# Second attention: the causal mask for the row maxima added on VectorE inside the maximum

## What was changed

The products with `maskS` go. At the start a tile `wall` is written, zeros in 896 columns and the mask of one diagonal block in the last 128, so that its last `keys` columns are the mask of a piece. In the causal attention, VectorE adds these columns to the piece and takes the maximum in one `tensor_tensor_reduce`, which also writes the sum as bf16 to `junk`, a view of `xnT` that is not read in this part of the stage. Ahead of each it increments a semaphore, `seen`, for which nothing waits. The full attention keeps its plain maximum.

```diff
@@ class Stage
             self.pool_step = new("pool_step")
+            if self.kind == "attn1":
+                self.seen = new("seen")
@@ build
+        wall = sb("wall", [P, N])
+        junk = xnT[:].bitcast(BF16)[:, 0:(NKT + 1) * NKT // 2 * P]
@@ head_max
                 for c in range(0, keys, BLK):
                     w = min(BLK, keys - c)
-                    diag = s.causal and c + w == keys
                     mm = in_columns(bank + c // BLK, 0, w, qs[0:KM, slot, q * P:(q + 1) * P], ks[0:KM, slot, c:c + w],
-                                    True, not diag)
-                    if diag:
-                        mm = in_columns(bank + c // BLK, w - P, w, ident_bf, maskS, False, True)
+                                    True, True)
                 return mm
@@ vector
             link(v.tensor_copy(cbf[:], consts[:, 0:4 * P]))
+            v.memset(wall[:, 0:N - P], 0.0)
+            link(v.tensor_copy(wall[:, N - P:N], consts[:, 2 * P:3 * P]))
@@ row_max
-                    wide = ps[:, bank:bank + 2, :].rearrange("p b c -> p (b c)")[:, 0:s.pieces.keys[q]]
+                    keys = s.pieces.keys[q]
+                    wide = ps[:, bank:bank + 2, :].rearrange("p b c -> p (b c)")[:, 0:keys]
+                    if s.causal:
+                        dve.sem_inc(s.seen, 1)
+                        c = q * (q + 1) // 2 * P
+                        return v.tensor_tensor_reduce(out=junk[:, c:c + keys], in0=wide, in1=wall[:, N - keys:N],
+                                                      scale=1.0, scalar=NEG, op0=ALU.add, op1=ALU.max,
+                                                      accum_out=rowmax[:, (r + 2) % RING, q:q + 1])
                     return v.tensor_reduce(rowmax[:, (r + 2) % RING, q:q + 1], wide, AX.X, ALU.max)
```

## The program it belongs to

```python
x = x + 0.5 * _L0_ffn_ref(...)      # mixture of experts
x = x + _L0_attn_ref(...)           # full attention
x = x + 0.5 * _L0_ffn_ref(...)
x = x + 0.5 * _L1_ffn_ref(...)
x = x + _L1_attn_ref(...)           # causal attention, the one that is changed
x = x + 0.5 * _L1_ffn_ref(...)

def _L1_attn_ref(...):
    scores = einsum('bqhd,bkhd->bhqk', Q, K) / sqrt(D_K)
    causal = tril(ones((Sx, Sx), dtype=bool))
    scores = where(causal, scores, -inf)
    attn = softmax(scores, axis=-1)
    out = einsum('bhqk,bkhd->bqhd', attn, V).reshape(Bx, Sx, N_HEADS * D_K)
    return out @ W_o
```

## Where the time went without the edit

| | before |
|---|---|
| time, median of 3 runs | 2640.47 us (2640.15 to 2642.09) |
| time of the profiled execution | 2643.21 us |
| its span in the profile | 2641.4 us |
| PE busy | 2078.5 us (79%) |
| DVE busy | 1601.7 us (61%) |
| ACT busy | 1365.0 us (52%) |
| POOL busy | 732.7 us (28%) |
| mean granted TensorE clock | 0.891 |

### One profiled run, no edit

The page is one execution under the profiler, slowest core; times in us unless marked ns, Lnnn a source line. Parts: engine busy times, 40 slices in busy tenths (PEclk is TensorE's granted clock), DMA queues, the critical chain, the costliest instruction groups (busy, mean ns, idle before and its releaser), DMA issues.

```text
span 2641.4 us, 78739 instructions
## 1 busy us (share of the span) xinstructions
PE 2078.5 (79%) x32776; PEld 1438.0 (54%) x32776; DVE 1601.7 (61%) x2912; ACT 1365.0 (52%) x3028; POOL 732.7 (28%) x884
## 2 busy tenths in 40 slices
PE   1688347999999999974876148738999999993883
PEld 0577323555555555542765047714777777772773
DVE  6300498888888888866001950066777777758003
ACT  1433243777777777763432322233666666663221
POOL 0477421000000000001776137711111111100773
PEclk9799777999999999996998569965999999996997
DMA  3355512111111111102555313233111111101224
GB/s 100 120 168 169 126 48 74 33 32 32 31 33 33 33 33 31 32 6 80 184 165 146 82 28 83 68 85 98 44 45 44 45 45 45 45 24 48 74 76 121
DMA packets 146568, 185.61 MB, mean 70 GB/s; under 512 B 38433, under 2 KB 104897, under 8 KB 146113
## 3 DMA queue, kind: packets, MB, share of 16 engines
q1 hardware_dynamic: 127808, 143.14, 18.2%
q0 software_dynamic: 18432, 37.79, 5.4%
HBM read 133.66 MB, written 41.94 MB: 66 GB/s over the span
## 4 chain that ended last, share of the span: by engine, by line
PE 55%; DVE 16%; POOL 16%; issue 7%; DMA 4%; SPq 1%; ACT 1%; POOLq 0%; DVEq 0%; ACTq 0%
PE ps L807 32%; PE ps L885 14%; POOL results L954 8%; POOL work L945 7%; PE ps L714 2%; PE ps L726 2%; DMA work<-tokens_in,token_of 2%; DVE sums L1062 1%; DVE xnT L1185 1%; DVE x L1251 1%; PE ps L828 1%; DVE xn L1262 1%; DVE rowmax L1336 1%; DVE work L1181 1%; DVE xn L1257 1%
## 5 line engine op out<-in xcount | busy, mean ns | idle before, releaser
L620 ACT ACTIVATE work<-ps 128x512 f32<-128x512 f32 (+3 forms) x1792 | 909.3, 553 | 366.2 <-PE ps L807 354.6
L1336 DVE TENSOR_REDUCE rowmax<-ps 128x1 f32<-128x1024 f32 (+7 forms) x1024 | 978.7, 987 | 185.7 <-PE ps L807 173.6
L807 PE MATMUL ps<-qs,ks 128*32 128x512 bf16 (+3 forms) x7168 | 642.5, 358 | 0.1
L807 PE MATMUL ps<-ks,qs 96*32 96x512 bf16 (+3 forms) x7168 | 601.7, 365 | 11.5 <-DVE rowmax L1336 6.2
L885 PE MATMUL ps<-work,vr 128*32 128x256 f32 (+1 forms) x7424 | 601.3, 351 | 1.6 <-ACT osb L608 1.4
L945 POOL DMA_INDIRECT work<-tokens_in,token_of x288 | 279.3, 970 | 416.9 <-DVE token_of L1205 330.4
L1000 POOL TENSOR_TENSOR mp<-mf,nil 8x128 bf16<-8x128 f32 x128 | 57.2, 447 | 1153.8 <-DVE mf L1344 1153.8
L807 PEld LDWEIGHTS ps<-qs,ks 128*32 128x32 bf16 x7168 | 256.6, 96 | 122.1 <-ACT work L620 4.8
L807 PE MATMUL ps<-cbf 128*32 128x128 bf16 x4096 | 320.7, 221 | 0.0
L885 PEld LDWEIGHTS ps<-work,vr 128*32 128x32 f32 x7424 | 253.3, 109 | 113.5 <-issue 11.5
L954 POOL DMA_INDIRECT results<-work,row_of x288 | 281.2, 976 | 94.8 <-issue 84.1
(11 more groups left out here) (173 smaller groups left out, 1612.3 us busy)
## 6 DMA issues: line engine op xcount, KB each, us to landing
wts<-in_experts SPq DMA_DIRECT2D x80, 578.0 KB
qs<-q_parts SPq DMA_DIRECT2D x128, 144.0 KB
ks<-k_parts SPq DMA_DIRECT2D x384, 48.0 KB
work<-results SPq DMA_DIRECT2D x64, 256.0 KB, 5.1
tokens_in<-xn SPq DMA_DIRECT2D x8, 1024.0 KB, 5.1
wts<-in_experts SPq DMA_DIRECT2D x16, 512.0 KB
q_parts<-parts SPq DMA_DIRECT2D x48, 128.0 KB, 2.4
k_parts<-parts SPq DMA_DIRECT2D x48, 128.0 KB, 2.4
```

The source lines that it names most:

```text
L620: nc.scalar.activation(ws[:, kt, hf * BLK + lo:(hf + 1) * BLK], ps[:, g % 3, lo:BLK], ACT.Exp, scale=s.scale).then_inc(s.exp_done, 1)
L807: mm = nc.tensor.matmul(ps[own, bank, c0:c1], weights[:, own], moving, start=start, stop=stop, skip_group_check=True)
L1336: return v.tensor_reduce(rowmax[:, (r + 2) % RING, q:q + 1], wide, AX.X, ALU.max)
```

## Expected

The prediction took TensorE to bound the second attention. From 2640 us it took 28 us for the mask products and gave back 13 us for TensorE's waits, which made 2625 us, range 2610 to 2665.

## Measured

The edit cost 0.64% of the run time.

The changed kernel took 2657.16 us (median of 4 runs, 2655.67 to 2662.18), beside 2641.15 us for the kernel before; the ratio is 1.0064, with an interval from 1.0047 to 1.0081. It is slower, where faster was forecast; the time lies inside the stated range. The profiled span grew from 2641.4 to 2653.8 us.

What follows compares the result with a forecast made beforehand.

Steps and rivals of the forecast that it cites:

- TensorE is the limit of the second attention before the change: Second attention, 2100 to 2200 us: TensorE is busy for all 100 us, VectorE for 78.7, so TensorE sets the time.
- The mask products are worth 0.44 us per head, 28 us in all: Second attention, TensorE: dropping 32 mask products per head saves 8 x 55 ns, 28 us for 64 heads, all on the path.
- the price of 55 ns per product: TensorE, mask products: four overlap, so their price is the step between matmul widths, 380 - 325 = 55 ns per 128 columns.
- The second operand of the fused operation is free: VectorE's maximum: an add from PSUM and SBUF over 256 columns takes 425 ns, the plain maximum 424.
- Each maximum costs VectorE 100 ns more, of which 0.2 us per head reaches TensorE: VectorE, eight maxima per head: an estimated 100 ns each, needing 7.25 of 7.76 us; TensorE's waits give back 13 us.
- Slower only if each maximum costs 207 ns more, 2675 us: Rival, second attention: VectorE needs 8.1 us per head and still waits, 8.75 us per head; chance of slower 0.33.
- Preparing the wide mask takes under 1 us: Mask preparation: writing the wide mask was expected to cost under 1 us.

## Review

### Why the prediction was wrong

The main cause: ahead of each fused maximum (mask added and maximum taken in one operation), the change increments a semaphore for which nothing waits. VectorE's wait for the filled piece then ends in that increment, and the maximum starts 176 ns after TensorE filled the piece instead of 23 ns. The ring between the two engines holds two pieces and TensorE's queue is in order, so this delay reaches TensorE, whose weight loads now wait 1.3 us per head for maxima (62.1 us in some 47 heads, most of it while earlier matmuls still ran), where before they had no such wait. One of the stage's 64 heads then takes 8.425 us, after 8.245. With the increments taken out of the change and nothing else altered, the kernel took 0.9965 of the time before, where the change took 1.0064. With the increments added to the kernel before, and nothing else, it took 1.0063.

Point by point:

- **TensorE is the limit of the second attention before the change.** Right as far as work taken from it made the kernel faster. The row it was read from, TensorE busy for 100 us of 100, doesn't show that VectorE's delays are hidden: with the increments alone added to the kernel before, TensorE was again busy for 100 us of 100 and the whole chain of waits, and each head took 0.235 us longer.
- **The mask products are worth 0.44 us per head, 28 us in all.** The mechanism was right, the size too large. With the products left out and VectorE's plain maximum kept, one head fell by 0.29 us, from 8.245 to 7.953, and the kernel to 0.9935; a shorter operation in place of the reciprocal may be some 0.04 us of that. TensorE's queue then waits once per head for a maximum (0.2 us) and once for an exponential of ScalarE (0.3 us). Whether these waits or the price of 55 ns per product account for the rest is not shown.
- **The second operand of the fused operation is free.** Right: 1224 ns for 1024 columns, where the plain maximum took 1225.
- **Each maximum costs VectorE 100 ns more, of which 0.2 us per head reaches TensorE.** This is the step that failed. It priced the accumulator read and the increment together, as busy time of VectorE, and compared the sum with VectorE's free time. VectorE did not get busier (6.39 us per head, after 6.48). The accumulator read of 83 ns starts before the fused operation ends, and the next operation starts at the same time; without the increments, the fused form cost 0.10 us per head for all eight maxima. The increment lasts 21 ns, but ahead of the piece of 1024 columns the maximum started 127 ns after its end (median of 48). It is latency between "filled" and "started", paid where VectorE was idle anyway, and it cost 0.37 us per head. So the term of 0.2 us per head measured 0.47, more than the 0.29 that the products gave back.
- **Slower only if each maximum costs 207 ns more, 2675 us.** The direction that came true, by another way: not VectorE's work, but the hand-over. A piece is freed 1332 / 8 = 167 ns later after its fill, on average. That the measured 2657 us lie inside 2610 to 2665 us is luck: the sum was 2625 us, and the one slower way that was priced lay outside, at 2675 us.
- **Preparing the wide mask takes under 1 us.** Right: in the trace it is 805 + 163 ns.

The Trainium skill ("VectorE: DVE Perf Modes", section "Two Vector instructions with no wait between them") counts an operation with an accumulator output as two instructions; this trace agrees, with 436 reads of 83 ns. In its section "The DRAIN you can't avoid", a chain of copies took 13.88 us with a semaphore after each copy and with one at the end alone: "the semaphore costs nothing extra here". Where the next piece was filled before VectorE got to it, this trace has the same picture: the maximum of 768 columns starts 94 ns before the previous piece is freed, with the increments as without them. Where VectorE waits for the piece, the trace differs, and the measurement decides: a semaphore step behind the wait makes the start 112 ns later with the plain maximum and 153 ns with the fused one.

What stays open: why the maximum starts 127 ns after the end of the increment, and not at once. Moving the increment ahead of the wait, so that the maximum itself carries the wait, brought the start back to 24 ns for the pieces that VectorE waits for, and the head from 8.43 to 8.15 us. The 0.10 us that remained fit the 99 ns by which, behind the division of the output, the added increment delays the next maximum; no run takes that one increment out. The plain maximum starts 86 ns after the increment's end and the fused one 127, and why they differ is open too. Whether a step of another kind in that place costs the same, and whether the full attention would suffer in the same way, was not tried.

### What to carry to other kernels

Where two engines hand pieces to each other through a shallow ring, price a change by the time from "filled" to "freed", not by the busy time of the engine that gets the work; VectorE was idle for a fifth of the time and the kernel still got slower. In a loop like this one, let the instruction that does the work carry the wait, and put a semaphore step that must be there ahead of the wait: steps behind it, some 150 ns at the pieces that VectorE waited for, turned a change worth about 0.35% into a loss of 0.64%; ahead of it they still ate up the gain (0.9996 of the time before). A row in which the limiting engine is always busy doesn't show that it is never held up: here it read 100 us of 100 both before and with a delay that made each head 0.235 us longer. Count what gets done in the stretch, or time one round.

### What the runs showed of the hardware

- An increment between VectorE's wait and its next instruction moves the start from 23 to 135 ns after the signal with a plain maximum, and to 176 ns with the fused one, though its own record is 21 ns long. From the start of the increment to that of the maximum it is 107 ns with the plain and 148 ns with the fused one.
- The accumulator read of the fused maximum has a record of 83 ns, but from start to freed place the fused pieces, without the increments, took only 3 to 15 ns more than the plain ones (1244 for 1236 ns at 1024 columns, 438 for 435 at 256).
- Writing 1024 columns of bf16 and reading a second operand cost VectorE no time: the fused operation took 1224 ns, the plain maximum 1225.
